# Key sums written for two groups at once, with three state buffers and two buffers of value rows

**Profiler page.** The page is one execution under the profiler, slowest core; times in us unless marked ns, Lnnn a source line. Parts: engine busy times, 40 slices in busy tenths (PEclk is TensorE's granted clock), DMA queues, the critical chain, the costliest instruction groups (busy, mean ns, idle before and its releaser), DMA issues. The chain is left out here.

```text
span 391.1 us, 5488 instructions; the slowest of 8 cores (385.2 to 391.1 us)
## 1 busy us (share of the span) xinstructions
PE 338.8 (87%) x1928; PEld 205.9 (53%) x1928; DVE 284.9 (73%) x453; ACT 152.5 (39%) x303; POOL 69.4 (18%) x75
## 2 busy tenths in 40 slices
PE   0795748999999988999999580899899999998996
PEld 0522213666666656666666360464444447776675
DVE  3899979999788996899994677499974342194112
ACT  1354443222222221222223540553775562547751
POOL 3372650000001220223510054310000000300000
PEclk9999887999999998999999956699999999999999
DMA  6997779899999999992007821000000000000001
GB/s 150 268 263 256 172 153 235 213 259 313 270 303 297 291 312 317 317 280 74 15 14 259 278 62 60 0 2 1 2 0 3 0 2 0 2 0 2 3 2 55
DMA packets 20860, 53.80 MB, mean 138 GB/s; under 512 B 7184, under 2 KB 11952, under 8 KB 19168
## 3 DMA queue, kind: packets, MB, share of 16 engines
q1 hardware_dynamic: 17616, 42.09, 39.2%
q0 software_dynamic: 2784, 11.02, 8.9%
q10 hardware_dynamic: 432, 0.34, 0.3%
HBM read 54.08 MB, written 6.03 MB: 154 GB/s over the span
## 5 line engine op out<-in xcount | busy, mean ns | idle before, releaser
L1101 PE MATMUL b_bank<-b_up_w,b_xgT 128*128 128x384 f32 (+2 forms) x300 | 80.6, 416 | 0.6 <-ACT b_xgT L898 0.6
L1101 PEld LDWEIGHTS b_bank<-b_up_w,b_xgT 128*128 128x128 f32 x300 | 52.6, 191 | 31.7 <-issue 13.5
L1134 PE MATMUL b_bank<-b_down_w,b_work 128*128 128x256 f32 x180 | 48.7, 400 | 1.2 <-ACT b_work L889 1.2
L1685 ACT ACTIVATE b_prob<-b_bank 128x384 f32<-128x384 f32 (+1 forms) x72 | 35.4, 542 | 14.5 <-PE b_bank L1867 14.3
L882 ACT ACTIVATE b_work<-b_bank 128x384 f32<-128x384 f32 (+1 forms) x30 | 13.9, 464 | 66.7 <-PE b_bank L1101 65.0
L712 DVE TENSOR_TENSOR_SCAN b_fwd<-consts,b_kv 128x512 f32<-128x512 f32 x32 | 38.8, 1213 | 0.0
L714 DVE TENSOR_TENSOR_SCAN b_bwd<-b_kv,consts 128x511 f32<-128x511 f32 x32 | 38.3, 1196 | 0.0
L1134 PEld LDWEIGHTS b_bank<-b_down_w,b_work 128*128 128x128 f32 x180 | 31.1, 192 | 10.3 <-issue 5.8
L1764 PE MATMUL b_bank<-b_xh,ffn 128*128 128x512 f16 x96 | 30.4, 379 | 0.0
L1863 PE MATMUL b_bank<-b_qT,b_kz 96*128 96x192 f16 (+4 forms) x128 | 27.3, 273 | 2.2 <-ACT b_prob L1685 2.0
L1019 PE MATMUL b_bank<-b_work 128*128 128x512 f16 x66 | 19.6, 455 | 10.9 <-ACT consts L929 7.5
(11 more groups left out here) (256 smaller groups left out, 563.5 us busy)
## 6 DMA issues: line engine op xcount, KB each, us to landing
b_up_w<-in_ffn_up SPq DMA_DIRECT2D x8, 1408.0 KB, 13.8
b_v_rep<-scratch_v SPq DMA_DIRECT2D x128, 64.0 KB
b_down_w<-in_ffn_down SPq DMA_DIRECT2D x8, 768.0 KB, 14.7
b_v_rep<-in_ffn_up SPq DMA_DIRECT2D x4, 768.0 KB, 5.3
b_xg<-scratch_xg SPq DMA_DIRECT2D x15, 128.0 KB
scratch_yg<-b_work SPq DMA_DIRECT2D x15, 128.0 KB
scratch_xg<-b_bwd SPq DMA_DIRECT2D x1, 1536.0 KB, 12.3
ffn<-in_ffn_down SPq DMA_DIRECT2D x1, 1536.0 KB
```

Of the source, the lines that this page charges most:

```text
L1101: ins = pe.matmul(ps[:, to:to + size], xgT[:, j % 2, c], up_w[:, j % NW, c, first:first + size], start=c == 0, stop=c == C2 - 1)
L1134: ins = pe.matmul(bank[6][:, 0:D], hidT[0:size, j % 2, m], down_w[0:size, j % NW, m], start=m == 0, stop=m == HT0 - 1)
L1685: act.activation(prob[i % 2][:, heads[0]:heads[0] + len(heads), 0:width], src, ACT.Exp, scale=0.25).then_inc(s["exp_out"], 1)
```

**Old kernel.**

| what | value |
|---|---|
| time, median of 3 runs (lowest to highest) | 395.11 us (394.5 to 396.39) |
| the profiled execution's own time | 392.81 us |
| span of its slowest core (core 7) | 391.1 us |
| spans of all cores | 385.2 to 391.1 us |
| busy: TensorE, VectorE, ScalarE, GpSimd | 338.8, 284.9, 152.5, 69.4 us |
| scans, forward and backward (L712, L714) | 38.8 + 38.3 us |
| the three other operations of a group (L699, L719, L726) | about 1.22 us each |

**Computes.**

```python
def fwd_step(S, inp):
    rt, kt, vt, wt = inp
    S = jnp.exp(wt)[..., None] * S + kt[..., None] * vt[..., None, :]
    return (S, jnp.einsum('bhk,bhkv->bhv', rt, S))
_, y_f = lax.scan(fwd_step, S0, (r_h, k_h, v_h, wd))
def bwd_step(S, inp):
    rt, kt, vt, wt = inp
    y = jnp.einsum('bhk,bhkv->bhv', rt, S)
    S = jnp.exp(wt)[..., None] * (S + kt[..., None] * vt[..., None, :])
    return (S, y)
_, y_b = lax.scan(bwd_step, S0, (r_h, k_h, v_h, wd), reverse=True)
y = (y_f + y_b).transpose(1, 0, 2, 3).reshape(B, T, D)
y = y * jax.nn.sigmoid(dx @ gate_w + gate_b)
...
x = x + mixer(xn) + experts(xn)      # layer zero: both read the same normalised input
```

**Modification.** Groups are taken in the order 0, 4, 1, 5, 2, 6, 3, 7 of each half instead of 0 to 7. Two neighbouring groups then belong to four different blocks of 32 rows, and TensorE sums them in one go, once the second is weighed. The forward states get three buffers instead of two, the replicated value rows two instead of three. The staging area of layer one's weights, which lay in the three value-row buffers, is split between the value rows and the products `kv`, and its second load waits for the last scan.

```diff
-        GROUPS = [(c, q) for c in range(C2) for q in range(K // VQ)]
+        GROUPS = [(c, q) for c in range(C2) for m in range(K // VQ // 2) for q in (m, m + K // VQ // 2)]
...
-        VR = 3
+        VR = 2
+        FW = 3
...
-        fwd = sb("fwd", [P, 2, VQ, T])
+        fwd = sb("fwd", [P, FW, VQ, T])
...
-        stage1 = v_rep[:].rearrange("p i j t -> p (i j t)").rearrange("p (s n) -> p s n", s=2)
+        stage1 = [x.rearrange("p i j t -> p (i j t)")[:, 0:MT1 * P] for x in (v_rep[:], kv[:])]
...
+                if i == 1:
+                    sp.wait_ge(scanned, 2 * VQ * NG)
...
                 if s == step_of(3 * NG - 4) + 1:
                     load_ffn1(0)
+                if s == step_of(3 * NG - 2) + 1:
                     load_ffn1(1)
...
-                if n >= 2:
-                    dve.wait_ge(y_ps, n - 1)
+                if n >= FW:
+                    dve.wait_ge(y_ps, (n - FW) // 2 + 1)
...
-            def sum_keys(n):
-
-                c, q = GROUPS[n]
-                pe.wait_ge(weighed, n + 1)
-                if q == 0 and c:
-                    pe.wait_ge(y_made, c)
-                for j in range(VQ):
-                    rows, at = divmod(q + j * (K // VQ), 4)
-                    ins = pe.matmul(bank[7][32 * rows:32 * rows + 32], key_sum[:, KEPT - HC * at:KEPT - HC * at + 32],
-                                    fwd[:, n % 2, j], start=at == 0, stop=at == 3)
+            def sum_keys(pair):
+                pe.wait_ge(weighed, 2 * pair + 2)
+                if pair == NG // 4:
+                    pe.wait_ge(y_made, 1)
+                for n in (2 * pair, 2 * pair + 1):
+                    for j in range(VQ):
+                        rows, at = divmod(GROUPS[n][1] + j * (K // VQ), 4)
+                        ins = pe.matmul(bank[7][32 * rows:32 * rows + 32], key_sum[:, KEPT - HC * at:KEPT - HC * at + 32],
+                                        fwd[:, n % FW, j], start=at == 0, stop=at == 3)
                 ins.then_inc(y_ps, 1)
...
                 if s == SCAN_STEPS:
-                    sum_keys(NG - 1)
+                    sum_keys(NG // 2 - 1)
...
-                for n in range(NG - 1):
-                    if s == SUM_STEPS[n]:
-                        sum_keys(n)
+                for pair in range(NG // 2 - 1):
+                    if s == SUM_STEPS[2 * pair + 1]:
+                        sum_keys(pair)
```

More of the change, by code:

```diff
@@ L236, in layer_zero @@
         y_sq = tw[:].rearrange("p (n d) -> p n d", d=K)
-        ysel = fwd[:].rearrange("p i j t -> p (i j t)").rearrange("p (k t d) -> p k t d", k=2, d=D)
+        ysel = fwd[:, 0:2].rearrange("p i j t -> p (i j t)").rearrange("p (k t d) -> p k t d", k=2, d=D)
         def pair_of(high, low, c):
@@ L270, in layer_zero @@
         tw_h, tw_l = (part_of(g[:, 1], n * T, T) for n in range(2))
-        stage1 = v_rep[:].rearrange("p i j t -> p (i j t)").rearrange("p (s n) -> p s n", s=2)
+        stage1 = [x.rearrange("p i j t -> p (i j t)")[:, 0:MT1 * P] for x in (v_rep[:], kv[:])]
         FFN1 = [(a["ffn1_up"][:, n, c], keep["up_h"][:, n, c], keep["up_l"][:, n, c]) for n in range(2) for c in range(C2)]
-        assert stage1.shape[2] == MT1 * P
         vecs_in, mixer_in, late_in = (sem(n) for n in ("vecs_in", "mixer_in", "late_in"))
@@ L393, in load_ffn1 @@
                     sp.wait_ge(kv_made, NG)
+                if i == 1:
+                    sp.wait_ge(scanned, 2 * VQ * NG)
                 if i >= 2:
                     sp.wait_ge(ffn1_l_made, i - 1)
-                sp.dma_start(stage1[:, i % 2], FFN1[i][0]).then_inc(stage1_in[i % 2], 16)
+                sp.dma_start(stage1[i % 2], FFN1[i][0]).then_inc(stage1_in[i % 2], 16)
             def load_consts1():
@@ L504, in gather_outputs @@
             def gather_outputs():
-                pool.wait_ge(y_ps, NG)
+                pool.wait_ge(y_ps, NG // 2)
                 for n in range(2):
@@ L711, in scan @@
                 for j in some:
-                    dve.tensor_tensor_scan(fwd[:, n % 2, j, :], w[:, c, :], kv[:, n % 2, j, :], 0.0,
+                    dve.tensor_tensor_scan(fwd[:, n % FW, j, :], w[:, c, :], kv[:, n % 2, j, :], 0.0,
                                            ALU.mult, ALU.add).then_inc(scanned, 1)
@@ L718, in sum_ways @@
                 dve.wait_ge(scanned, 2 * VQ * (n + 1))
-                dve.tensor_tensor(fwd[:, n % 2], fwd[:, n % 2], bwd[:], ALU.add).then_inc(summed, 1)
+                dve.tensor_tensor(fwd[:, n % FW], fwd[:, n % FW], bwd[:], ALU.add).then_inc(summed, 1)
             def weigh(n):
@@ L725, in weigh @@
                 dve.wait_ge(unit_out, unit_end["r"] - 1 + c)
-                dve.tensor_tensor(fwd[:, n % 2], fwd[:, n % 2],
+                dve.tensor_tensor(fwd[:, n % FW], fwd[:, n % FW],
                                   r[:, c].rearrange("p (o t) -> p o t", o=1).broadcast_to([P, VQ, T]), ALU.mult)\
@@ L730, in gate_y @@
             def gate_y(c):
-                dve.wait_ge(y_ps, (c + 1) * (K // VQ))
+                dve.wait_ge(y_ps, (c + 1) * (K // VQ) // 2)
                 dve.scalar_tensor_tensor(y[:, c], gate[:, c], 1.0, bank[7][:], ALU.add, ALU.mult).then_inc(y_made, 1)
@@ L822, in low_ffn1 @@
                 dve.wait_ge(ffn1_h_made, i + 1)
-                dve.tensor_tensor(FFN1[i][2], stage1[:, i % 2], FFN1[i][1], ALU.subtract).then_inc(ffn1_l_made, 1)
+                dve.tensor_tensor(FFN1[i][2], stage1[i % 2], FFN1[i][1], ALU.subtract).then_inc(ffn1_l_made, 1)
             for q in range(AHEAD):
@@ L967, in high_ffn1 @@
                 act.wait_ge(stage1_in[i % 2], 16 * (i // 2 + 1))
-                act.activation(FFN1[i][1], stage1[:, i % 2], ACT.Copy).then_inc(ffn1_h_made, 1)
+                act.activation(FFN1[i][1], stage1[i % 2], ACT.Copy).then_inc(ffn1_h_made, 1)
             def copy_y_half(c, tiles, ps):
```

**Forecast.** The prediction took PE, back to back from roughly 65 to 210 us, as the bound, with DVE close behind. PE's 8 us less 1.5 for DVE and 1.5 for late rows gave 5 us: 390.0 us, between 385.8 and 395.0.

**Effect.** New time over old: 1.0183, so slower.

The changed kernel takes 402.14 us (median of 4 runs, 399.59 to 402.61) against 394.81 us before (394.09 to 396.39, 4 runs): ratio 1.0183, 95% interval 1.0139 to 1.0228. It is slower, by 1.4 to 2.3%. In some runs of a program one die of the chip is slower than the other; such runs are left out of every time, ratio and interval given here. The profiled execution took 401.84 us with a span of 400.1 us on its slowest core, core 6. The spans of the cores run from 389.0 to 400.1 us, before from 385.2 to 391.1.

A forecast was written before the change was run, and what follows sets the result against it.

The forecast's parts named there:

- The saving on TensorE: Experts' stage: a pair of groups costs what one key sum did, 1.05 us; eight of sixteen sums, about 8 us, leave PE.
- The forecast job of TensorE: Experts' stage: PE's job, two steps, would take about 9.45 us in place of 9.96 us.
- The step that failed: Value-row loads after the first ones, with one buffer fewer: they keep about two groups, 17 us, and should land in time.
- one wait of VectorE of 1.5 us near the start: Group 2's product, starting at 70.60 us two us after its last load issue: one wait of 1.5 us for rows.
- The opposite case of the forecast: Rows late for nearly every group: DVE waits 0.8 us in fourteen, 11 us against 8 saved, near 398 us; slower, 0.11.
- The second step that failed: Experts' stage, roughly 65 to 210 us: about 8 us of PE time saved, less 3 us, shortens the stage.
- 3 us of waits on VectorE's side: Experts' stage: two deductions from PE's 8 us, 1.5 for DVE's small slack and 1.5 for one wait for rows.
- The term for VectorE: Experts' stage: DVE needs some 9.2 us a job plus normalisation, its slack nearly used up; 1.5 us off the saving.

**Why the prediction was wrong.**

The change was forecast at 390.0 us, between 385.8 and 395.0, and took 402.14.

**The saving on TensorE was right.** The forecast said that four row blocks run side by side, so that a pair's sum costs what one group's had, 1.05 us. A pair takes 1.07 us, with eight records in place of four. The Trainium skill, "TensorEngine Tiling (Array Packing)", Key Properties, says that different tiles can run matmuls in parallel; the trace agrees, with twice the records in 1.07 us. The forecast job of TensorE, 9.45 us in place of 9.96, is also what came out with most row loads left out, 9.38 us, and in the changed kernel itself before the stalls: two jobs in 18.75 us, from 110 to 129 us on the slowest core.

**The step that failed: that the value rows, with one buffer fewer, "keep about two groups, 17 us, and should land in time".** The forecast priced the lost buffer at one wait of VectorE of 1.5 us near the start. That wait was 0.67 us. The price was elsewhere: on the slowest core, between 140 and 176 us, three groups waited 5.02, 1.80 and 8.15 us, because loads took 22 to 27 us from first issue to use, and VectorE lost 7.8 to 15.6 us so on every core. The landing time had been taken as safe although the DMA queues were seen to be full, and in the full stretch it was not fixed: transfers of 128 KB landed in 9.6 or in 21.3 us at the same DMA share. The opposite case of the forecast, 11 us of waits for rows and an end near 398 us, had one of the two causes, spread over fourteen groups where three took nearly all, and got a chance of 0.11. With two row buffers and the new staging put into the kernel before, and nothing else, the time was 397.94 us against 393.43.

**The second step that failed: that TensorE's 8 us were free to take.** The forecast let them leave the stage but for 3 us of waits on VectorE's side, and put waits for stores and tokens at nothing. With the third row buffer given back to the changed kernel, no group waited for rows, and it still took 398.49 us against 393.43. From 102 to 142 us the DMA engines of every core have a share of 0.95 to 1.03 and move 282 to 309 GB/s in every kernel that keeps its loads; on the slower cores they stay full to some 175 us. The experts' weights, tokens, outputs and value rows all pass through them, though not through one queue: the weights of the last seven jobs are loaded by GpSimd. Its queue and SyncE's take 35.6% and 64.5% of the time of the same 16 engines (the changed kernel's slowest core, 100 to 176 us).

Worked out from the sizes of the loads: a job with weights loaded from HBM brings 1408 + 768 KB of weights, 128 KB of tokens, 128 KB of output and 1.05 to 1.07 times 512 KB of rows, about 3.05 MB. In a job of 9.96 us that asks for 306 GB/s, in one of 9.38 us for 325. The first is within what the engines gave; the second is above it. That the queue grew for this reason is argued from these rates. What was measured is that stores and loads of 128 KB that had landed in 9.6 and 10.3 us took 20.0 and 21.3 us on the same core, and that ScalarE and TensorE waited for those: ScalarE 7.7 to 22.2 us by core for stores, against 0 to 5.6 us before. TensorE was full in this stretch before, and DMA was full beside it; only the first was read as the bound.

The Trainium skill, "DMA: Bandwidth & Descriptors", Bandwidth, gives a core about 358 GB/s when both cores of an HBM domain stream. Here no stretch of 40 us between 60 and 215 us came above 323 GB/s in a kernel that keeps its loads, so the measured rate decides.

**The main cause of the 7.3 us, then,** is a full DMA stretch that both halves of the change lean on: the pair sums ask for the same bytes sooner, the lost row buffer leaves less time for them to land. Each alone costs about as much (a ratio of 1.0123 to the kernel before with two row buffers and single sums, 1.0137 with pair sums and three buffers), both together 1.0183. That is less than their sum, as one shared limit would have it, but the intervals, 0.5 to 0.9% to either side, do not settle this. Taking bytes out of the stretch turns the sign: with most row loads left out the change is 3.7 us faster than the kernel before treated alike (388.44 and 392.14 us); with 1.5 MB issued eight steps later it goes from 402.14 to 396.32 us, and with the third buffer as well to 392.19. On five of eight cores of the changed kernel the tokens issued right behind that load held TensorE up, by 1.42 to 8.34 us.

**The term for VectorE was too small.** The forecast took 1.5 us off the 8 because VectorE would be nearly full. With most row loads left out, 3.7 us of the 8 arrived, so 4.3 us did not. VectorE was nearly full, up to 39.93 of 40 us in the middle of the stage, but TensorE's waits for it lay at the stage's two ends, 1.46 to 4.08 and 1.85 to 2.07 us by core.

Open is why the pair sums with three row buffers end 5.1 us above the kernel before and not level with it, as a mere limit would have it. The stalls cost something of their own: after the 4.71 us gap six records that take 1.46 us at full clock took 2.58 us, at a granted clock of 0.50 from 135 to 137 us. Whether that is all was not isolated. In the profiled executions the stage was as long as before in the mean of the cores (147.3 and 147.0 us) and longer on the slowest (151.1 and 149.5), and the profiled one was the fastest of four, so the traces do not settle it. Open too is how much of the gain without the row loads comes from their bytes and how much from SyncE, which no longer issues them (3.5 to 9 us a group) or waits for their buffers ahead of the tokens and stores behind them. The load moved by eight steps, a single issue, shows that bytes alone count, but not that they are all.

**What to carry to other kernels.**

An engine that is full is not yet the bound: look at the DMA share of the same stretch first, and work out what rate the faster loop would ask of it. Here the share was 1.0, and the microseconds saved on TensorE were paid back in waits. Size a prefetch buffer by what the transfers take to land when the queue is full, here 22 to 27 us, not by the time that the loop leaves them. Before speeding up such a stretch, move loads that nobody needs yet out of it: here moving 1.5 MB was worth 5 to 6 us to the two kernels with pair sums.

**What the runs showed of the hardware that was not expected.**

- Four row blocks of fp32 matmuls, 128 by 32 by 512, take 1.07 us, and two take 1.05: the third and fourth cost 0.02 us.
- A transfer of 128 KB took 9.6 to 10.3 us to land at a DMA share of 1.0 (medians, core 3), and 20.0 to 21.3 us on the same core at the same share and rate when the loop asked sooner. With most value rows left out and a share of 0.73 to 0.84 it took 5.2 to 7.7 us. Share and rate alone did not tell how long the queue was.
- The issue of eight loads of 64 KB by SyncE took 3.5 to 5.3 us in most places between 100 and 180 us, and on core 3 with pair sums and three row buffers 7.35 and 9.01 us.
- A load of 128 KB issued 0.6 us behind one of 1.5 MB on the same queue held TensorE up until 172.06 us, 30.5 us after its issue; the large load itself took 30.5 us.
- After a gap of 4.66 us the granted clock was 0.50, the lower of its two levels (1.2 and 2.4 GHz), from 171 to 177 us. Its mean over the window of ten microseconds was 0.66, and of the records behind the gap six took 2.77 us, not 1.46, and twelve 3.44 us, not 2.50.
